# Experts and attention of a layer in one software pipeline, behind a prologue with LayerNorm, decays and routers

**Profile.** One profiled execution on the slowest core, in us unless ns is written; L12 is line 12 of the kernel. 1 busy time (PEld: TensorE's weight loads), 2 busy tenths in 40 slices (PEclk: granted clock), 3 DMA queues, 4 the chain that ended last, 5 costly groups with the idle time before them and its releaser, 6 DMA issues.

```text
span 480.7 us, 11960 instructions; the slowest of 8 cores (476.4 to 480.7 us)
## 1 busy us (share of the span) xinstructions
PE 390.0 (81%) x4170; PEld 323.4 (67%) x4170; DVE 374.9 (78%) x954; ACT 334.3 (70%) x919; POOL 288.2 (60%) x298
## 2 busy tenths in 40 slices
PE   0847779896799777889889889889988998987763
PEld 0636678795589556678778777777876876876541
DVE  3257886757958476899999999999999999986441
ACT  2764657787566537679778778778778878878530
POOL 4954698986874233353666877776686684363201
PEclk9978999998899669999999999999999999999877
DMA  8897236653400103305306325435431000000000
GB/s 221 290 339 255 90 102 250 232 191 107 174 2 2 64 28 109 110 13 145 67 2 155 56 104 151 67 101 144 95 105 25 23 2 2 1 2 2 1 1 22
DMA packets 11402, 46.29 MB, mean 96 GB/s; under 512 B 1320, under 2 KB 3920, under 8 KB 7248
## 3 DMA queue, kind: packets, MB, share of 16 engines
q1 hardware_dynamic: 10048, 40.82, 25.8%
q0 software_dynamic: 1296, 4.72, 5.7%
HBM read 49.96 MB, written 0.29 MB: 105 GB/s over the span
## 4 chain that ended last, share of the span: by engine, by line
PE 29%; issue 15%; DVE 15%; POOL 3%; ACT 2%; DMA 1%; POOLq 0%; DVEq 0%
DVE neg_P L1382 5%; PE qk_ps L55 4%; PE v_ps L55 4%; PE b_X L1597 3%; DVE conv L78 3%; PE b_shared L1558 3%; PE b_shared L1652 2%; PE b_P L1585 2%; DVE yT L1427 2%; PE b_s L1660 1%; DVE R L1399 1%; PE b_shared L1677 1%; PE qk_ps L1549 1%; PE v_ps L1531 1%; DVE y L1409 1%
## 5 line engine op out<-in xcount | busy, mean ns | idle before, releaser
L313 POOL TENSOR_TENSOR expert_lo<-expert_raw,expert_hi 128x512 f16<-128x512 f32 x64 | 76.0, 1200 | 20.9 <-ACT expert_hi L385 20.6
L1205 ACT CAST X_XT<-b_X 128x256 f16<-128x256 f32 x160 | 60.3, 377 | 9.8 <-PE b_X L1597 9.3
L1110 POOL TENSOR_TENSOR y<-o_chunk,silu_z 128x256 f32<-128x256 f32 x16 | 11.6, 727 | 87.9 <-DVE o_chunk L1416 87.9
L1382 DVE TENSOR_TENSOR neg_P<-b_P,level_masks 128x128 f16<-128x128 f32 x160 | 45.6, 285 | 13.3 <-PE b_P L1585 9.8
L563 DVE TENSOR_TENSOR hidden_lo<-hid_ps,hidden_hi 128x256 f16<-128x256 f32 x64 | 26.7, 421 | 37.0 <-ACT hidden_hi L405 34.8
L398 ACT ACTIVATE hid_ps<-hid_ps,b 128x256 f32<-128x256 f32 x64 | 28.9, 451 | 32.5 <-PE hid_ps L719 31.8
L385 ACT CAST expert_hi<-expert_raw 128x512 f16<-128x512 f32 x64 | 38.7, 613 | 12.3 <-DMA expert_raw<-in_wffn 12.3
L1585 PE MATMUL b_P<-X_XT,A_hi 128*128 128x64 f16 x384 | 43.3, 194 | 3.0 <-ACT X_XT L1205 1.5
L1597 PE MATMUL b_X<-neg_P,X_XT 128*128 128x64 f16 x320 | 40.6, 194 | 4.5 <-DVE neg_P L1382 3.6
L78 DVE SCALAR_TENSOR_TENSOR conv<-v_ps,conv_w,conv 128x255 f32<-128x255 f32 (+2 forms) x96 | 41.5, 475 | 0.0
L78 DVE SCALAR_TENSOR_TENSOR conv<-qk_ps,conv_w,conv 128x255 f32<-128x255 f32 (+2 forms) x96 | 41.2, 468 | 0.1
(11 more groups left out here) (272 smaller groups left out, 1436.0 us busy)
## 6 DMA issues: line engine op xcount, KB each, us to landing
expert_raw<-in_wffn SPq DMA_DIRECT2D x16, 1024.0 KB, 6.7
w_raw<-in_wattn SPq DMA_DIRECT2D x16, 1024.0 KB, 8.0
w_hi<-in_wattn POOLq DMA_DIRECT2D x9, 512.0 KB, 5.7
decay_rows<-decay_scratch SPq DMA_DIRECT2D x16, 256.0 KB, 5.2
w_lo<-in_x SPq DMA_DIRECT2D x1, 1792.0 KB, 21.6
small_inputs<-in_small SPq DMA_DIRECT2D x1, 265.0 KB, 4.0
x_tok<-in_x SPq DMA_DIRECT2D x1, 256.0 KB, 3.1
out<-x_tok SPq DMA_DIRECT2D x1, 256.0 KB, 2.3
```

What stands on the lines that cost most here:

```text
L313: g.tensor_tensor(wl[:, u % (2 * ERING), cols], raw[:, u % URING, cols], wh[:, u % (2 * ERING), cols], ALU.subtract).then_inc(s_lo, 1)
L1205: a.copy(grown(XX[x.p], ch, k), grown(b_X, ch, k)).then_inc(s_X[ch], 1)
L1382: v.tensor_tensor(new, src, mk.unsqueeze(1).to_broadcast(wide), ALU.mult).then_inc(s_nP[ch], 1)
```

**Starting point.**

- median of 2 runs: 493.71 us (482.8 to 504.63)
- profiled execution: 482.51 us, span 480.7 us on the slowest core
- spans of the eight cores: 476.4 to 480.7 us
- mean granted TensorE clock: 0.942 to 0.953
- TensorE busy: 390.0 us (81%)
- VectorE busy: 374.9 us (78%)
- ScalarE busy: 334.3 us (70%)
- GpSimd busy: 288.2 us (60%)
- DMA: 46.29 MB, mean 96 GB/s

**Computes.**

```python
xn = _layernorm(x)                                    # x: (8, 256, 256)
# attention: 16 key heads, 32 value heads of 128 channels
qkv, z = xn @ W_qkv.T, xn @ W_z.T                     # then a causal conv of 4 taps and silu on qkv
beta = jax.nn.sigmoid(b_raw)
decay = jnp.exp(-jnp.exp(A_log) * jax.nn.softplus(a_raw + dt_bias))
def step(state, inp):                                 # q, k at unit length
    state = state * d_t[..., None, None]
    Sk = jnp.einsum('bhi,bhij->bhj', k_t, state)
    delta = (v_t - Sk) * b_t[..., None]
    state = state + jnp.einsum('bhi,bhj->bhij', k_t, delta)
    return state, jnp.einsum('bhi,bhij->bhj', q_t, state)
y = o * silu(z); y = y * rsqrt(mean(y * y) + 1e-6) * norm_w
s = y @ W_out.T
# experts: 8 of them, hidden size 1024, top 2
logits = _gelu(xn @ rw1) @ rw2
wgt, idx = jax.lax.top_k(softmax(logits), 2)
for e in range(8):
    Ye = _gelu(xn @ w1[e] + b1[e]) @ w2[e] + b2[e]
    Ce = _gelu(b1[e]) @ w2[e] + b2[e]
    for k in range(2):
        mask = idx[..., k] == e
        out = out + jnp.any(mask) * wgt[..., k:k+1] * jnp.where(mask[..., None], Ye, Ce)
x = x + s * silu(out)
```

**Modification.** One block becomes a prologue: LayerNorm of all batches, decays, routers, and the loads and low parts of the first head and the first half expert. The second block now takes, in each of 16 pipeline steps, one key head and one half expert (four chunks of 128 hidden channels). The lag grows from 4 to 5. All high parts of weights but the small ones come by a converting transfer that GpSimd issues, and GpSimd makes all low parts (`low_half`, four for the head and four for the half expert per step). Gelu and its rounding are done for two chunks (512 columns) at a time. The expert sum gets a bank of its own, and the shared banks become three, with a table of which use comes before which. Several rings shrink from three to two buffers. The first mask reads A in float32. The gate's silu and the bias terms of the experts move to the last steps. Left out below are allocations, the orders of the ScalarE (all but its beginning) and VectorE queues, which follow the same pattern, and the removed lines of the first block.

```diff
--- before.py
+++ after.py
@@ -23,38 +23,26 @@
 HALF = P // 2
 FW = KH * 768
 OW = 2 * H
+EW = KH * 4 * P + 4 * H
 RING = 3
-LAG = 4
-LOPARTS = 4
+PAIR = 2
+LAG = 5
 HW = FW + OW
-LOPART = HW // LOPARTS
-RRING = 3
-WRING = 8
-PRE = 7
+PART = 512
+HPARTS = HW // PART
+EPARTS = EW // PART
+RAWS = 3
+FRING = 4
+ORING = 8
 ERING = 3
-URING = 3
-EARLY = 3
 SMALL = P + KH * 64 + KH * P + NE + NE + 1 + 1
 ROUTE_EXP = 3
-ROUTE_STEPS = ROUTE_EXP + 16
-GATE_STEPS = ROUTE_STEPS + 3
+OTHER_EXP = ROUTE_EXP + 20
+COUNTED = OTHER_EXP + 18
 CORES = 8
-Step = namedtuple("Step", "j p")
...
+def low_half(g, S, kind, i, part):
+    cols = slice(part * PART, (part + 1) * PART)
+    if kind == "expert":
+        raw, slot, hi, lo = 2 * i + 1, i % ERING, "eh", "el"
+        here = cols
+    elif part < FW // PART:
+        raw, slot, hi, lo = 2 * i, i % FRING, "fh", "fl"
+        here = cols
+    else:
+        raw, slot, hi, lo = 2 * i, i % ORING, "oh", "ol"
+        here = slice(0, OW)
+    return g.tensor_tensor(S[lo][:, slot, here], S["raw"][:, raw % RAWS, cols], S[hi][:, slot, here], ALU.subtract)
+def prologue(nc, A, S, NB, NHK):
     NT = NB * 2
...
+            sp.dma_start(S["raw"][:, 0], A["wattn"][0]).then_inc(S["s_raw"][0], 16)
+            sp.dma_start(xo[:, 0:OEARLY], x[:, NT:NT + OEARLY, :]).then_inc(s_xo[0], 16)
+            for n, to in (("b1", S["b1"]), ("nmask32", nmask32), ("cw", S["cw"]), ("nw", S["nw"]), ("b2", S["b2r"])):
+                sp.dma_start(to[:], A[n]).then_inc(s_c2, 16)
+            sp.dma_start(S["raw"][:, 1], A["wexp"][0]).then_inc(S["s_raw"][1], 16)
+            sp.dma_start(xo[:, OEARLY:], x[:, NT + OEARLY:NT + NTO, :]).then_inc(s_xo[1], 16)
+            sp.dma_start(S["raw"][:, 2], A["wattn"][1]).then_inc(S["s_raw"][2], 16)
             sp.wait_ge(s_v, 8)
             sp.dma_start(A["dscr"], dcut[0:NV, :]).then_inc(s_dst, 16)
...
+            rstd_of(slice(NT, NT + OEARLY), 1)
             g.memset(S["nP"][:].rearrange("p k u t -> p (k u t)").bitcast(F32), 0.0).then_inc(s_cst, 1)
...
+            g.dma_start(S["fh"][:, 1], A["wattn"][1][:, 0:FW]).then_inc(S["s_fhd"][1], 16)
+            rstd_of(slice(NT + OEARLY, NT + NTO), 2)
+            pool.wait_ge(S["s_raw"][0], 16)
+            pool.wait_ge(S["s_fhd"][0], 16)
+            pool.wait_ge(S["s_ohd"], 16)
+            for k in range(HPARTS):
+                low_half(g, S, "head", 0, k).then_inc(S["s_hlo"], 1)
+            pool.wait_ge(S["s_raw"][1], 16)
+            pool.wait_ge(S["s_ehd"][0], 16)
+            for k in range(EPARTS):
+                low_half(g, S, "expert", 0, k).then_inc(S["s_elo"], 1)
...
+                a.activation(h1[:, p % 2], pp[p % 2][:], ACT.Gelu).then_inc(s_h1c, 1)
             xT_hi(0)
...
             act.wait_ge(s_ab, 1)
...
+            a.copy(ab[:], pab[:]).then_inc(s_abc, 1)
+            act.wait_ge(s_v, 1)
+            a.activation(erow[0:32, :], zrow, ACT.Abs).then_inc(s_a, 1)
+            a.activation(expa[:], alog, ACT.Exp).then_inc(s_a, 1)
+            act.wait_ge(s_a, 1)
+            a.activation(erow[0:32, :], erow[0:32, :], ACT.Exp, scale=-1.0).then_inc(s_a, 1)
+            a.activation(erow[32:64, :], ab[32:64, :], ACT.Exp, scale=-1.0).then_inc(s_a, 1)
             act.wait_ge(s_a, 4)
             a.activation(dcut[:], erow[0:32, :], ACT.Ln, bias=1.0).then_inc(s_a, 1)
...
             act.wait_ge(s_v, 5)
             a.activation(dcut[:], dcut[:], ACT.Exp, scale=nega[:, 0:1]).then_inc(s_a, 1)
...
+            router_hidden(0)
+            act.wait_ge(s_c2, 80)
+            a.activation(gb1[:], S["b1"][:], ACT.Gelu).then_inc(s_gb, 1)
+            act.wait_ge(s_gb, 1)
+            a.copy(gb1s[:, :, 0], gb1[:]).then_inc(s_gb, 1)
+            for p in range(1, NPAIR + 1):
+                if p < NPAIR:
+                    xT_hi(p)
+                if p > 1:
+                    router_hidden(p - 1)
+            act.wait_ge(s_r, ROUTE_EXP)
+            a.activation(own.t0[:], own.t0[:], ACT.Exp).then_inc(s_ex, 1)
+            act.wait_ge(s_r, OTHER_EXP)
+            a.activation(oth.t0[:], oth.t0[:], ACT.Exp).then_inc(s_ex, 1)
...
+            dve.wait_ge(s_xo[0], 16)
+            ln_stats(xo, range(OEARLY), NT).then_inc(s_st, 1)
+            dve.wait_ge(s_abc, 1)
+            decay(v.tensor_scalar(zrow, ab[0:32, :], dtb, None, ALU.add))
+            ln_mean_var(range(OEARLY), NT, 1)
+            other_normed(1)
+            dve.wait_ge(s_a, 2)
+            decay(v.tensor_scalar(nega[:], expa[:], -1.0, None, ALU.mult))
+            dve.wait_ge(s_a, 4)
+            decay(v.tensor_scalar(erow[32:64, :], erow[32:64, :], 1.0, None, ALU.add))
+            decay(v.reciprocal(gb[32:64, :], erow[32:64, :]))
+            dve.wait_ge(s_a, 5)
+            decay(v.scalar_tensor_tensor(dcut[:], zrow, 0.0, dcut[:], ALU.max, ALU.add))
+            decay(v.memset(zrow, 0.0))
+            dve.wait_ge(s_a, 6)
+            first = lambda a: a.rearrange("p (n t) -> p n t", t=P)[:, :, 0:1]
+            decay(v.tensor_copy(first(zrow), first(dcut[:])))
+            decay(v.memset(first(dcut[:]), 0.0))
+            decay(v.tensor_tensor_scan(gb[0:32, :], dcut[:], zrow, 0.0, ALU.mult, ALU.add))
+            xT_lo(1)
+            other_normed(2)
+            dve.wait_ge(s_gt, 1)
+            decay(v.tensor_copy(S["col"][:], pgt[:]))
+            decay(v.tensor_scalar(S["ngin"][:], S["col"][:, :, 0:32], -1.0, None, ALU.mult))
             wide_own = [P, NT, NE]
             spread = lambda w: w[:].unsqueeze(2).to_broadcast(wide_own)
...
             pe.wait_ge(s_sw, 1)
             transposes(0)
             pe.wait_ge(s_xl, 1)
...
+            pe.wait_ge(s_sw, 3)
+            project(pab[:], (wabh, wabl), W2, 0).then_inc(s_ab, 1)
             router(0)
...
+def main_phase(nc, A, S, NB, NHK):
     NT = NB * 2
     NJ = NB * NHK
...
         ysq = sb("y_sq", [P, 4, P])
         ysum = sb("y_sq_sum", [P, 4])
         yme = sb("y_mean_sq_eps", [P, 4])
...
         b_X = bank("b_X", [P, 2, 2, 2, P])
...
+        used_before = {
+            "qk": [(2, "v_tok"), (1, "qk")],
+            "v": [(0, "bias")],
+            "z": [(4, "prod"), (0, "v")],
+            "qk_tok": [(4, "y_T"), (1, "sims"), (0, "hidden0")],
+            "v_tok": [(2, "out1"), (-1, "qk")],
+            "qk_T": [(0, "qk_tok")],
+            "sims": [(-1, "hidden0"), (0, "qk_T")],
+            "out0": [(-3, "qk"), (-1, "v_tok"), (1, "out1")],
+            "out1": [(0, "out0")],
+            "y_T": [(-3, "sims"), (1, "y_T")],
+            "prod": [(-4, "v"), (-3, "z"), (1, "prod")],
+            "hidden0": [(1, "qk_T")],
+            "hidden1": [(1, "z")],
+            "bias": [(0, "hidden1")],
+        }
+        def take(x, use):
+            for back, before in used_before[use]:
                 if 0 <= x.j - back < NJ:
...
+                    for s in readers[before]:
                         ready(nc.tensor, s, x.j - back)
                     return
...
+            def expert_hi(x):
+                t = x.j + 1
+                if t < 2 * NE:
+                    if t >= ERING:
+                        ready(pool, s_pr[0], t - ERING)
+                        ready(pool, s_pr[1], t - ERING)
+                        ready(pool, s_b1, t - ERING)
+                    g.dma_start(eh[:, t % ERING], A["wexp"][t]).then_inc(s_ehd[t % 2], 16)
             def head_hi(x):
...
+                h = x.j + 2
+                if h < NHK:
+                    if h >= FRING:
+                        ready(pool, s_z, h - FRING)
+                    g.dma_start(fh[:, h % FRING], A["wattn"][h][:, 0:FW]).then_inc(s_fhd[h % 2], 16)
+                    if h % 2 == 0:
+                        if h >= ORING:
+                            ready(pool, s_out, h + 1 - ORING)
+                        g.dma_start(oh[:, h % ORING:h % ORING + 2], A["wattn"][h:h + 2, :, FW:HW]
+                                    .rearrange("h p w -> p h w")).then_inc(s_ohd, 16)
...
+            def expert_lo(x, part):
+                t = x.j + 1
+                if t < 2 * NE:
+                    if part == 0:
+                        pool.wait_ge(s_raw_w[(2 * t + 1) % RAWS], 16 * ((2 * t + 1) // RAWS + 1))
+                        pool.wait_ge(s_ehd[t % 2], 16 * (t // 2 + 1))
+                    low_half(g, S, "expert", t, part).then_inc(s_elo, 1)
...
             def step(at_lag):
...
+                at_lag(2, expert_lo, 1)
+                at_lag(2, unit)
+                at_lag(2, expert_lo, 2)
+                at_lag(2, expert_lo, 3)
+                at_lag(5, rms)
+                at_lag(2, head_hi)
+                at_lag(3, A_lo)
+                at_lag(1, expert_hi)
+                at_lag(2, decays_strict)
+                at_lag(1, entering)
+                at_lag(1, head_lo, 0)
+                at_lag(5, y_unit)
+                at_lag(1, head_lo, 1)
+                at_lag(4, gated_1)
+                at_lag(2, weigh_k)
+                at_lag(1, head_lo, 2)
+                at_lag(1, head_lo, 3)
```

(164 more changed lines are left out.)

1050 lines of the change are left out of this document (357 added, 693 removed).

**After the run.** Slower: a run takes 5.6% more time than it did.

The change made the kernel slower. Its median is 509.38 us of 11 runs (506.11 to 515.78), against 483.18 us for the kernel before in the same comparison; the ratio is 1.056, 95% interval 1.052 to 1.060. The profiled execution's slowest core spans 511.8 us, the others 495.4 to 506.3 us. A few executions of every kernel run some per cent slower with cores at a lower granted clock; the medians in this text include them, the ratios leave them out.

What follows compares the result with a forecast made beforehand. TensorE was taken to bound the merged pipeline, with four engines near their limits. Prologue 62 + attention 316.5 + half experts 81 = 459.5 us, less a little overlap in the light first steps: 457 us, range 430 to 489.

Steps and rivals of the forecast that it cites:

- 23 us per step: Merged pipeline: TensorE 22 us per head, taken as 23 us; 5.4 us more over some 15 full steps, 81 us.
- The forecast's 20 us for GpSimd: Pipeline step: 13.6 us per head while splitting head weights, plus four splits of 1.2 us and its transfers, about 20 us.
- 62 us instead of 164: Work before the pipeline: LayerNorm of all batches, decays and routers, one dependent chain mostly on VectorE, 62 us instead of 164.
- The rival named in the forecast: Pipeline and prologue: in-order queues and three shared banks make steps 25 us, routing chain 70 us, 497 us total; slower 0.12.

**Why the prediction was wrong.**

Predicted were 457 us with a range of 430 to 489, faster by 5%; measured 509.4 us, slower by 5.6%.

**The main cause is a transfer that GpSimd issues and waits for in the same pipeline step.** The converting transfer of the next head's high weight parts lands 8.9 us after its issue (median); GpSimd has between 5 and 6 us of other work before it needs it, and then stands still, 53.8 us over 13 steps on the slowest core. Work that TensorE needs, the normalised y, is queued behind that wait. The kernel before issued the same kind of transfer two turns of the queue ahead of its first use (`head_hi` took head x.j + 4 and `head_lo` head x.j + 2, both at lag 0), and never waited for it. With this issue and that of the output weights beside it, which stand in one function, moved a step earlier, and nothing else, the kernel took 483.1 instead of 509.4 us, its step 21.7 instead of 25.3 us. That is half of the distance between forecast and result; the loads of the start, below, are nearly all of the rest.

**Step of the sum that failed: "23 us per step".** It took the largest busy time per step (TensorE, 22 us) and added one for friction. The busy times were right: 171.98 us of TensorE in 200 us, at 25.3 us per step, are 21.8 us, and 21.0 where the granted clock was 1.00 and not 0.97; GpSimd's 160.54 us are 20.3 us, forecast about 20; ScalarE's 154.06 us are 19.5, forecast about 20, with two table loads of 1.28 us in each step; VectorE's 149.10 us are 18.9, forecast 19. What was missing is that GpSimd's queue is a serial loop whose length is its work plus the landing that nothing covers. From 200 to 420 us it waited 3.6 us per step for the transfer (32.7 / 9) and 1.2 us for VectorE's sums of squares of q and k (11.0 / 9): 20.3 + 3.6 + 1.2 = 25.1 of the 25.3 us. The forecast's 20 us for GpSimd had the transfers' issue in it and not their landing. The order of GpSimd's calls in the diff showed the place, the load of head h and the first use of head h in the same turn of the queue. The profile of before did not show the size: there such a transfer landed in 5.7 us (median), which 5 to 6 us of work would about have covered; the waits came because it took 8.9 us in the changed kernel.

**Step that failed by size: "62 us instead of 164" for the prologue.** It took 76.3 us. The forecast counted VectorE's work and not what it waits for: x of the other batches, behind 1 MB of raw weights, came only at 22.65 us. With x loaded first the kernel was 8 to 10 us faster and the pipeline began at 67 us. Then the first steps wait for the second half expert, which no term of the sum had; having it loaded in the prologue gave another 6 to 10 us.

**What was right.** TensorE sets the floor of the merged pipeline once nothing starves it. With the transfer issued a step earlier it was busy 213.6 of 220 us, 21.0 us of a step of 21.7. Taking 7/8 of the experts' low-part work off GpSimd as well left the time at 479.9 us and the step at 22.3 us, again with 21.0 us of TensorE in it; there TensorE waited about 1 us per step for VectorE, after VectorE instructions that took 2.5 to 3.4 us beside GpSimd's. No run made TensorE's own work smaller, so that it alone is the bound is argued from these shares; GpSimd, with 21.3 us of work and of waiting for VectorE in the same step, is as near. With the transfer early and the start's loads in order the kernel took 460.4 us, 0.954 of the kernel before and 3 us from the forecast's 457. The forecast described that kernel and not the one of the diff: it priced a pipeline in which no load is waited for. That the two numbers lie so close owes something to luck, as the step was 1.3 us shorter than forecast and the pipeline's start later than 62 us.

**The rival named in the forecast**, a step of 25 us and 497 us in all, had the right size of the step but put it down to in-order queues and three shared banks of PSUM, and its 70 us for the prologue were short as well. The banks did not make the step 25 us: with the transfer issued a step earlier the same banks gave 21.7 us. The in-order queue did, through the transfer's landing in it. A slower kernel had been given a chance of 0.12, which was too small.

**What is left open.** With the experts' low-part work on GpSimd cut to 1/8 and the transfer left in its place, the kernel gained 20.7 us of the 24 to 34 expected. The wait for the transfer was still there, 36.7 to 72.6 us on the eight cores of one execution that was slower than most; how much of the missing gain it holds is not measured. Why the transfer lands later than in the kernel before, and what the step would be with GpSimd's work small and no collision with VectorE, was not tried.

**What to carry to other kernels.**

A software pipeline is not priced by the busiest engine alone. Walk once around each in-order queue, and for every transfer that the queue both issues and waits for, compare the landing time with the work between the two; what is left over is added to the step, and everything queued behind it is late too. Leave a margin, as the landing grew from 5.7 to 8.9 us between these two kernels. Issue such a transfer a full step ahead, and order the loads of a start by first use: a few lines of order were worth 49 us here, more than the 26 us by which the restructured kernel was slower without them. The Trainium skill, page "DMA: Bandwidth & Descriptors", section "Rules for kernel authors", says to issue a transfer early and wait on it late; the 26.3 us of the one moved line agree.

**What the runs showed of the hardware.**

VectorE and GpSimd held each other up where certain of their instructions met. In the changed kernel VectorE's hidden_lo (two inputs from SBUF, 512 columns) took 678 ns at least and 1037 ns in the mean:

```profile
L1276 DVE TENSOR_TENSOR hidden_lo<-hidden_gelu,hidden_hi x32: 678/1012/1719, 89.5 to 464.9; 128x512 f16<-128x512 f32 x32
```

The three numbers are minimum, median and maximum in ns. What ran beside it decided. Two of them in one step, with GpSimd's work at that time (start us, us):

```profile
238.73 0.68 DVE L1276 TENSOR_TENSOR hidden_lo<-hidden_gelu,hidden_hi 128x512 f16<-128x512 f32 x1
238.83 1.48 POOL L860 TENSOR_TENSOR rnorm<-ssq,minus_half 128x4 f32<-128x4 f32 x1 [0.52 <-DVE ssq L1139]
...
242.69 1.35 DVE L1276 TENSOR_TENSOR hidden_lo<-hidden_gelu,hidden_hi 128x512 f16<-128x512 f32 x1
240.29 3.19 POOL L65 TENSOR_TENSOR expert_lo<-weights_raw,expert_hi 128x512 f16<-128x512 f32 x2
```

On this core the twelve that ran beside GpSimd's rnorm (128 x 4 elements) alone took 682 to 693 ns, and the twelve that met the end of expert_lo (128 x 512) and then y_rms took 1331 to 1395 ns. Not every meeting costs time: one beside a single expert_lo took 678 ns. The delay went the other way too: those twelve y_rms (128 x 4) took 1456 to 1467 ns and the other four, beside no hidden_lo, 1003 to 1008 ns. The Trainium skill, page "GPSIMD Engine Reference", section "1. Specifications", names the SBUF interfaces as shared with VectorE, with contention against VectorE instructions that have two SBUF inputs; these times agree.

With GpSimd's subtractions for the experts cut to 64 columns and the transfer early, the median was 690 ns but the mean 1463 ns. Nine of the 32 took 2.5 to 3.4 us, all of them beside a row of GpSimd's instructions, subtractions and DMA issues:

```profile
277.46 3.37 DVE L1277 TENSOR_TENSOR hidden_lo<-hidden_gelu,hidden_hi 128x512 f16<-128x512 f32 x1
277.29 1.17 POOL L876 TENSOR_TENSOR A_lo<-A,A_hi 128x512 f16<-128x512 f32 x1
278.40 0.58 POOL L804 DMA_DIRECT2D expert_hi<-in_wexp  x1
279.00 1.27 POOL L855 TENSOR_TENSOR E_strict_beta<-E_incl_beta,identity_beta 128x512 f32<-128x512 f32 x1
```

Of the landing times, 8.9 us for 384 KB of float16 was more than the 5.7 us that 512 KB took in the kernel before. Up to three converting transfers are now issued within 3 us, beside up to 2 MB of raw weights per step; which of the two lengthens the landing was not tried.
